# Scores of a chunked recurrence in column tiles of 64 tokens, with r placed and scores times v in one matmul per head

## The edit

- Levels 0 to 5 run in tiles of 64 tokens, one matmul for both heads of a pair: k of all 128 channels by 64 tokens as weights, and r placed in a tile `rbd` where each head's channels have columns of their own and the rest is zero. A chunk has 104 score matmuls, where it had 368.
- ScalarE places r for each of the seven levels, by two copies, ahead of TensorE and of VectorE's scaling of r.
- Masked copies cover six levels and tiles of 64 tokens; level 5 is no longer copied by ScalarE.
- Scores times v is one matmul per head with 128 weight columns, where it was four of 32.
- The two PSUM pairs become four single banks with other waits; the bonus sums move into one of them; work between the levels is moved a little.

```diff
-        LOW = 5
+        LOW = 6
 
         ident = sb("ident", [P, P])
-        masks = sb("masks", [P, LOW + 2, QUAD // 2], I32)
+        masks = sb("masks", [P, LOW + 2, HALF // 2], I32)
...
+        rbd = sb("rbd", [P, 2, CB, 2 * HALF])
         decays = sb("decays", [P, 2, CB * CHUNK])
-        near = sb("near", [P, H, QUAD])
+        near = sb("near", [P, H, HALF])
...
-        ps_a = [ps(f"a{n}", [P, 2, 512]) for n in range(2)]
+        ps_a = [ps(f"a{n}", [P, 512]) for n in range(4)]
...
-        LEVEL_USE, KEYS, TURNED = (0, 2, 3, 4, 6, 7, 8), 1, 5
-
-        def pair_of(parity, use):
-
-            return ps_a[(parity + use) % 2]
-
-        def by_bank(ap):
-
-            return ap.rearrange("p (j x o) r -> p j x o r", j=2, o=2)
+        LEVEL_USE, SUMS, KEYS, TURNED = (0, 4, 5, 6, 9, 10, 11), 1, 2, 7
+
+        def bank_of(use):
+
+            return ps_a[use % 4]
...
             def scale_r(i, parity, l):
 
-                dve.wait_ge(a_done.sem, a_done.now(i, l))
+                dve.wait_ge(rbd_done.sem, rbd_done.now(i, l))
...
-            def copy_level(i, parity, l):
+            def copy_level(i, l):
                 dve.wait_ge(a_done.sem, a_done.now(i, l))
-                if l == 3:
+                if l == 2:
                     dve.wait_ge(diag_done.sem, diag_done.now(i))
                 elif l:
                     dve.wait_ge(cp_done.sem, cp_done.now(i, l - 1))
@@ -1156,14 +1157,13 @@
                 hop(dve, passed)
                 dst = near[:].rearrange("p h (n u s) -> p h n u s", u=2, s=1 << l)[:, :, :, 1, :]
                 msk = masks[:, l, :].rearrange("p (n s) -> p n s", s=1 << l).unsqueeze(1)
-                bank = pair_of(parity, LEVEL_USE[l]).rearrange("p j (b r) -> p (j b) r", r=HEAD)[:, :, :QUAD // 2]
-                src = bank.rearrange("p h (n s) -> p h n s", s=1 << l)
+                src = bank_of(LEVEL_USE[l])[:].rearrange("p (h n s) -> p h n s", h=H, s=1 << l)
                 dve.copy_predicated(dst, msk.to_broadcast(dst.shape), src).then_inc(cp_done.sem, 1)
...
+                        copy_level(i, l)
                     if l == 0 and has(i, 2):
                         normed(i)
-                    if l == 1 and has(i, 3):
-                        y_low(i, parity)
                     if l == 1 and has(i, 1):
                         decay_state(i, parity)
-                    if l == 2 and has(i):
+                    if l == 1 and has(i):
                         copy_diagonal(i)
+                    if l == 2 and has(i, 3):
+                        y_low(i, parity)
                     if l == 3 and ahead:
-                        block_decays(i, pair, parity, 1, range(2))
+                        block_decays(i, pair, parity, 1, range(LEVELS))
                     if l == 4 and has(i, 1):
                         head_variances(i)
-                    if l == 5 and has(i, 2):
-                        gate(i)
                     if l == 5 and has(i, 1):
                         add_state(i, parity)
                     if l == 6 and ahead:
                         products(i, pair, parity, 1)
-                    if l == 6 and ahead:
-                        block_decays(i, pair, parity, 1, range(2, LEVELS))
+                    if l == 6 and has(i, 2):
+                        gate(i)
...
+            def place_r(i, parity, l):
+
+                if l:
+                    act.wait_ge(r_done.sem, r_done.now(i, l - 1))
+
+                if l >= 2:
+                    act.wait_ge(a_done.sem, a_done.now(i, l - 2))
+                else:
+                    act.wait_ge(a_done.sem, a_done.now(i - 1, LEVELS - 2 + l))
+                for j in range(2):
+                    rows = slice(HEAD * j, HEAD * j + HEAD)
+                    right = halves(rb[rows, parity], l)[:, :, :, 1, :]
+                    dst = rbd[rows, (l + parity) % 2, :, HALF * j:HALF * j + HALF]
+                    placed = act.copy(dst.rearrange("p b (n s) -> p b n s", s=1 << l), right)
+                placed.then_inc(rbd_done.sem, 1)
+
+            def place_first(i, pair, parity, of):
+                q = (parity + of) % 2
+                act.wait_ge(r_loaded[q], 16 * (use_of(pair, parity, of) + 1))
+                place_r(i + of, q, 0)
...
-                for q in range(P // QUAD):
-                    rows = slice(QUAD * q, QUAD * q + QUAD)
+                for q in range(2):
+                    rows = slice(HALF * q, HALF * q + HALF)
                     spread = act.copy(at[rows, parity, :, rows], near[rows, :, :])
                 spread.then_inc(near_done.sem, 1)
...
-            def copy_fifth(i, parity):
-                act.wait_ge(a_done.sem, a_done.now(i, 5))
-                act.wait_ge(o_done.sem, old(o_done, i, 2))
-                bank = pair_of(parity, LEVEL_USE[5]).rearrange("p j (x r) -> p j x r", r=P)[:, :, :, :QUAD]
-                for k in range(2):
-                    for odd in range(2):
-                        low = QUAD * (2 * k + odd)
-                        dst = by_bank(at[HALF * k:HALF * k + QUAD, parity, :, HALF * k + QUAD:HALF * k + 2 * QUAD])
-                        copied = act.copy(dst[:, :, :, odd], bank[low:low + QUAD])
-                copied.then_inc(wide_done.sem, 1)
-
             def copy_sixth(i, parity):
                 act.wait_ge(a_done.sem, a_done.now(i, 6))
-                bank = pair_of(parity, LEVEL_USE[6]).rearrange("p j (x r) -> p j x r", r=P)[:, :, :, :HALF]
+                act.wait_ge(o_done.sem, old(o_done, i, 2))
                 for odd in range(2):
-                    copied = act.copy(by_bank(at[:HALF, parity, :, HALF:])[:, :, :, odd],
-                                      bank[HALF * odd:HALF * odd + HALF])
+                    src = bank_of(LEVEL_USE[6])[HALF * odd:HALF * odd + HALF, :].rearrange(
+                        "p (x j r) -> p x j r", j=2, r=HALF)
+                    copied = act.copy(by_pair(at[:HALF, parity, :, HALF:])[:, :, odd], src)
...
             def body(i, pair, parity):
                 if has(i):
+                    place_r(i, parity, 1)
                     copy_sums(i)
                 if has(i, 1):
-                    copy_keys(i, parity)
+                    copy_keys(i)
                 if has(i, 3):
                     y_high(i, parity)
                 if has(i):
+                    place_r(i, parity, 2)
                     copy_turned(i)
+                    place_r(i, parity, 3)
+                    place_r(i, parity, 4)
                 if has(i, 1):
                     squares(i)
+                if has(i):
+                    place_r(i, parity, 5)
                 if has(i, 2):
-                    scale_norm(i, parity, 0)
-                    scale_norm(i, parity, 1)
+                    scale_norm(i, 0)
+                    scale_norm(i, 1)
+                if has(i):
+                    place_r(i, parity, 6)
+                if has(i, 1):
+                    root(i)
+                if has(i) and has(i, -1):
+                    place_first(i, pair, parity, 1)
...
-            def wait_pair(i, l):
+                pe.transpose(bank_of(SUMS)[:, CHUNK:CHUNK + P], turned[:], ident[:]).then_inc(d_done.sem, 1)
+
+            def wait_bank(i, l):
 
                 if l == 0:
-                    pe.wait_ge(wide_done.sem, wide_done.now(i - 1, 0))
+                    pe.wait_ge(yt_done.sem, old(yt_done, i, 3))
                 elif l == 2:
-                    pe.wait_ge(kt_copied.sem, kt_copied.now(i - 1))
-                elif l == 5 and has(i, 2):
-                    pe.wait_ge(yt_done.sem, yt_done.now(i - 2))
+                    pe.wait_ge(d_copied.sem, d_copied.now(i))
+                elif l == 3:
+                    pe.wait_ge(kt_copied.sem, kt_copied.now(i - 1, 0))
+                elif l == 6 and has(i, 2):
+                    pe.wait_ge(yt_done.sem, yt_done.now(i - 2, 0))
                 else:
-                    pe.wait_ge(cp_done.sem, cp_done.now(i, {1: 0, 3: 1, 4: 3, 5: 2, 6: 4}[l]))
+                    pe.wait_ge(cp_done.sem, cp_done.now(i, {1: 0, 4: 2, 5: 3, 6: 1}[l]))
 
             def level(i, pair, parity, l):
 
                 if l == 0:
                     pe.wait_ge(kw_loaded[parity], 32 * (pair + 1))
-                    pe.wait_ge(r_loaded[parity], 16 * (pair + 1))
                 else:
                     pe.wait_ge(k_done.sem, k_done.now(i, l - 1))
-                    pe.wait_ge(r_done.sem, r_done.now(i, l - 1))
-                wait_pair(i, l)
-                hop(pe, level_open)
-                bank = pair_of(parity, LEVEL_USE[l])
-                right = halves(rb[:, parity], l)[:, :, :, 1, :]
+                pe.wait_ge(rbd_done.sem, rbd_done.now(i, l))
+                wait_bank(i, l)
+                bank, placed = bank_of(LEVEL_USE[l]), rbd[:, (l + parity) % 2].rearrange("p b (j r) -> p b j r", j=2)
                 for b in range(CB):
-                    x, odd = divmod(b, 2)
                     if l < LOW:
```

(128 more changed lines are left out.)

8 lines of the change are left out of this document (1 added, 7 removed).

## The computation

```python
# r, k, v, w, g: [4096, 1024] from matmuls on mixed, normalized tokens; w = exp(-exp(dd)), g = silu(...)
def step(S, inputs):
    r_t, k_t, v_t, w_t = inputs
    kv = k_t[..., :, None] * v_t[..., None, :]
    out_t = jnp.einsum('bhn,bhnm->bhm', r_t, u[None, :, :, None] * kv + S)
    S = kv + w_t[..., :, None] * S
    return (S, out_t)
_, outs = jax.lax.scan(step, S0, (rh, kh, vh, wh))
out = (out - mean) * jax.lax.rsqrt(var + EPS)          # per head
out = out.reshape(Bq, Tq, Cq) * ln_gamma + ln_beta
return jnp.einsum('bta,ca->btc', out * g, W_o)
```

## Where the time went without the edit

| | before |
|---|---|
| median of the runs | 3697.69 us |
| the profiled execution: its own time, span | 3710.23 us, 3708.4 us |
| TensorE busy over the span | 3262.0 us (88%), 41,312 instructions |
| VectorE, ScalarE, GpSimd busy | 1869.6, 1022.5, 1072.9 us |
| TensorE, 2400 to 2800 us, in 40 slices of the page | 7 or 8 tenths busy |
| levels 5 and 6, TensorE busy in 2500 to 2700 us | 3.8 and 3.5 us |
| ScalarE busy in 2480 to 2800 us | 94.41 us |

### One profiled run, no edit

One profiled execution on the slowest core, in us unless ns is written; L12 is line 12 of the kernel. 1 busy time (PEld: TensorE's weight loads), 2 busy tenths in 40 slices (PEclk: granted clock), 3 DMA queues, 4 the chain that ended last, 5 costly groups with the idle time before them and its releaser, 6 DMA issues. The chain is left out here.

```text
span 3708.4 us, 98838 instructions
## 1 busy us (share of the span) xinstructions
PE 3262.0 (88%) x41312; PEld 2479.4 (67%) x41312; DVE 1869.6 (50%) x2545; ACT 1022.5 (28%) x1845; POOL 1072.9 (29%) x685
## 2 busy tenths in 40 slices
PE   6999599999999999889995788878778888859999
PEld 2222278888888888668884666666666666748887
DVE  6764354565456555454433655555555555533332
ACT  3553322222223222222211323223223223322221
POOL 1110143344433443233322323323223323202121
PEclk9998599999999999999996688888888888979999
DMA  6543453353335333333313333323333333232221
GB/s 198 166 142 101 124 166 123 120 169 126 125 121 171 123 122 123 115 120 122 120 68 94 115 94 95 107 89 100 91 92 96 100 94 98 83 114 85 85 90 68
DMA packets 332956, 422.28 MB, mean 114 GB/s; under 512 B 32792, under 2 KB 198040, under 8 KB 332600
## 3 DMA queue, kind: packets, MB, share of 16 engines
q1 hardware_dynamic: 332600, 416.80, 35.7%
HBM read 270.43 MB, written 144.71 MB: 112 GB/s over the span
## 5 line engine op out<-in xcount | busy, mean ns | idle before, releaser
L694 POOL TENSOR_TENSOR p_xx<-p_h 128x512 f32<-128x512 f32 x256 | 392.3, 1533 | 1042.0 <-DVE p_prod L746 872.4
L855 PE MATMUL p_out<-p_hi,p_whi 128*128 128x512 f32 x1536 | 604.2, 393 | 5.3 <-DVE p_wlo L733 5.3
L855 PE MATMUL p_out<-p_lo,p_whi 128*128 128x512 f32 x1536 | 605.0, 394 | 0.0
L855 PE MATMUL p_out<-p_hi,p_wlo 128*128 128x512 f32 x1536 | 604.2, 393 | 0.0
L1097 POOL TENSOR_TENSOR r_kb<-r_kb,r_decays 128x512 f32<-128x512 f32 x192 | 312.7, 1629 | 723.4 <-PE r_a L1433 586.8
L746 DVE SCALAR_TENSOR_TENSOR p_prod<-p_mix,p_maa,p_xx 128x512 f32<-128x512 f32 x256 | 192.1, 750 | 631.7 <-issue 463.3
L1433 PE MATMUL r_a<-r_rb,r_kb 64*32 64x16 f32 x20480 | 229.9, 197 | 197.5 <-issue 158.2
L1433 PEld LDWEIGHTS r_a<-r_rb,r_kb 64*32 64x32 f32 x20480 | 205.0, 116 | 296.5 <-issue 295.8
L1146 DVE TENSOR_TENSOR r_rb<-r_rb,r_decays 128x512 f32<-128x512 f32 x192 | 133.7, 696 | 490.1 <-PE r_a L1433 444.1
L807 ACT ACTIVATE p_stage<-p_out 128x512 f32<-128x512 f32 x256 | 153.1, 598 | 777.7 <-PE p_out L855 777.7
L738 DVE TENSOR_TENSOR p_lo<-p_xf,p_hi 128x512 fp32r<-128x512 f32 x256 | 365.0, 1434 | 0.2
(11 more groups left out here) (136 smaller groups left out, 5156.8 us busy)
## 6 DMA issues: line engine op xcount, KB each, us to landing
p_h<-hT SPq DMA_DIRECT2D x256, 256.5 KB, 2.9
p_factor<-in_factors SPq DMA_DIRECT2D x128, 256.0 KB, 2.8
n_x<-in_hidden SPq DMA_DIRECT2D x32, 512.0 KB, 6.1
hT<-n_h SPq DMA_DIRECT2D x64, 256.0 KB, 2.9
wT<-n_stage SPq DMA_DIRECT2D x64, 256.0 KB, 2.1
kT<-p_stage SPq DMA_DIRECT2D x64, 256.0 KB, 2.1
rT<-p_stage SPq DMA_DIRECT2D x64, 256.0 KB, 2.1
gT<-p_stage SPq DMA_DIRECT2D x64, 256.0 KB, 2.1
```

The costliest lines, as they stand in the source:

```text
L694: pool.tensor_tensor(xx[:, b % 2, :], h[:, b, 0:WIN], h[:, b, 1:WIN + 1], ALU.subtract).then_inc(xx_ready.sem, 1)
L855: mm = pe.matmul(ps_out[n % 4][:], left, right, start=b == 0 and xs is hi and ws is w_hi, stop=b == CB - 1 and xs is lo)
```

## Measured

Run time went down by 7.3%.

The kernel after takes 3429.74 us, the median of 4 runs (3429.06 to 3429.79), beside 3698.76 us before: ratio 0.9271, interval 0.9255 to 0.9287, 269 us less.

The account below looks back on a forecast made before the run. TensorE paces the recurrence's 32 chunks, 39.6 us each; scores and scores times v fall from 17.6 to 12.5 us, 5.1 less, taken as 6 with waits and clock: 32 x 6 = 192 us, so 3,505 us, between 3,425 and 3,600.

Parts of the forecast that it names:

- The forecast that the pauses for issue were the cost: TensorE's score matmuls, levels 0 to 4: 35.4 us busy and 29.0 us of issue waits in five chunks, 12.9 us per chunk.
- what follows from the end of the pauses: Recurrence on TensorE: fewer issue waits elsewhere (1.2 us of r times state), higher clock, some data waits; 5.1 becomes 6 us per chunk.
- The price of a score level: TensorE, levels 0 to 5: priced by the state product, 1.36 us for 32 records, so six levels cost 8.2 us.
- nothing is won: TensorE, scores times v: 32 records with 128 weight columns cost 3.3 us, like r times state, against 3.2 us before.
- The rival, a chain of mask copies, scaling and placement: Chain over two engines makes every level wait another 1.5 us: 42 us per chunk, 3,770 us; chance of slower 0.06.
- 5 to 7 us of other TensorE work between two levels: TensorE between levels: this other work stands against some 5 to 6 us of copy, scaling and placement.
- The expected 5 us more of VectorE work: VectorE per chunk: masked copies double in size, 6 x 1.1 and 2.2 us for the diagonal, about 5 us more.
- The doubled mask copies: VectorE's masked copies, six per chunk: 1.1 us each, from 0.55 us for 256 columns.

## Looking back

### Why the prediction was right in direction and range, and too small in size

**The main cause.** TensorE stood still for 7.9 of 40.0 us per chunk waiting for its own instructions, since the tiny score matmuls used them up faster than they were supplied (1,009 matmul records per chunk), and its clock was low behind these pauses. The change cuts the records to 385 per chunk; idle time goes to 0 and the mean granted clock from 0.85 to 1.00, a chunk takes 29.1 us, and the kernel 3429.74 in place of 3698.76 us. It is shown by a run of the kernel before with only the score matmuls of levels 0 to 4 changed, half as many with twice the weight columns and twice the columns of r (for half of the rows other scores are then kept than should be, by copies of the same cost): 3524.2 us against 3710.8, 0.9485 of before (0.9461 to 0.9510), about 70% of the gain, with idle time at 3.4 us and the clock at 0.89. Of its 6.1 us per chunk, 0.6 us are cheaper matmuls. And in the other direction: splitting the scores of the new kernel again, at equal busy time (7.0 against 6.9 us per chunk) and with scores times v in four parts in both, took 3464.81 us in place of 3400.56. That it was instructions that were waited for stands in the trace of the kernel before: from 2400 to 2800 us TensorE paused 57 times for more than 0.2 us, 78.0 us together, and every pause ended 1.2 to 2.6 us after a block of instructions had landed, half of them 1.33 to 1.49 us after it. From an instant chosen at random there, the last landing lies 1.07 to 3.43 us back in half of the cases.

**The forecast that the pauses for issue were the cost: right.** The prediction read 29.0 us of issue waits in five chunks and a level that stopped with 5 records to go, and expected them to end. They did, all 7.9 us per chunk; its sum held 5.8 of them, and part of the rest in the 0.9 us below.

**The step that was mis-sized: what follows from the end of the pauses.** The prediction netted 5.1 us per chunk from scores and scores times v and added 0.9 us for waits elsewhere and the clock, against some new waits for data, 6 us per chunk. In the steady stretch it was 10.9. Of that, 7.9 us are idle time; no new wait appeared on TensorE in that stretch. The other 3.0 us are busy time that fell from 32.1 to 29.1 us per chunk, though at full clock the scores and scores times v have about 2 us more work than before (8.0 against 7.7 us for the seven levels, 2 x 2.00 against 2 x 1.10 us for scores times v). So by this estimate the clock alone gave back about 5 us, most of it in work that the change doesn't touch: r times state, with the same instructions, fell from 32.9/10 = 3.3 to 29.9/13.8 = 2.2 us per chunk. That all of the work speeds up when the pauses end was given less than a microsecond; it should have been a term of its own. The first four of the 32 chunks gained nothing (139.5 us after, 139.2 before), hence 8.4 us as the mean of all.

**The price of a score level: the right shape, 1.4 us too high.** 8.2 us for six levels was taken from the update of the state, whose matmuls have the same shape, at a mixed clock; it was 94.3/13.8 = 6.8 us, as that clock went up too.

**Scores times v, "nothing is won": wrong, it is a loss.** The prediction priced a matmul of 128 weight columns by r times state, 3.3 us for 32 records. That one uses 64 rows and takes 1.11 us per 16 records; with 128 rows they take 2.00 us, and scores times v rose from 3.2 to 4.0 us per chunk, from 2.2 to 4.0 at full clock. The shapes of the two differ in the rows, and the price doesn't carry over. With this part alone undone the new kernel is faster, 3400.56 in place of 3429.74 us, and with this part alone added to the kernel before that one is slower, 3751.82 us, 1.0096 (1.0073 to 1.0118).

**The rival, a chain of mask copies, scaling and placement: it came about in the first chunks only, but it is near.** From 2000 to 2300 us TensorE waited 18.7 us for the placement of r, and not at all from 2400 to 2800 us. The prediction held it off by 5 to 7 us of other TensorE work between two levels. That was misread: in a chunk of the trace before, from 2519 to 2559 us, it is 2.8 to 2.9 us for four of the seven intervals and 3.2, 4.5 and 5.2 us for the others; after it is 2.7 to 3.7. What held the chain off is that scaling r waits for its placement and no longer for the matmuls. (The rival's time, 42 us per chunk and 3,770 us in all from another wait of 1.5 us at every level, doesn't come out of its own terms: 39.6 - 6 + 7 x 1.5 is 44.1 us.) The expected 5 us more of VectorE work were 0.2 us: 174.22/8.0 = 21.8 us per chunk before, 241.69/11.0 = 22.0 after. The doubled mask copies cost 0.92 us each, where 1.1 was expected, and the two large products of a chunk fell from 2.07 to 1.22 us each. Made to wait for the matmuls of its level as before, the scaling of r brought the kernel to 3506.88 us, 2.2% above the kernel after, with 20.1 us of waits for placement from 2400 to 2800 us. r running ahead of the levels keeps placement hidden; it is not where the main part of the gain came from, since the kernel before with half as many score matmuls reached 0.9485 without it.

**A first form of the cause that fell.** The new kernel fetches no instructions from 2400 to 2800 us, and it looked as if this were the point. Rolled over four chunks, TensorE's loop fetched 49 packets in that stretch, 3.6 per chunk, and the time was 3432.37 us, 0.9233 (0.9212 to 0.9253). Fetching costs next to nothing at this density: the 2.2 us left idle are four pauses, one per turn of the loop. With the period of a chunk from the trace:

| kernel, scores times v in four matmuls per head or in one | records per chunk | packets of instructions per chunk | us per chunk | idle | clock |
|---|---|---|---|---|---|
| before (v in four) | 1,009 | 9.0 | 40.0 | 7.9 | 0.85 |
| before, v in one | 913 | 7.9 | 40.6 | 5.3 | 0.80 |
| before, half as many score matmuls | 689 | 6.4 | 33.9 | 3.4 | 0.89 |
| after, v in four, scores split in two | 673 | 6.1 | 30.7 | 2.4 | 0.97 |
| after, v in four | 481 | 4.5 | 28.8 | 0.9 | 1.00 |
| after, loop over four chunks | 385 | 3.6 | 29.2 | 0.2 | 1.00 |
| after (v in one) | 385 | 0 | 29.1 | 0 | 1.00 |

A packet is 1.47 MB/90 = 16.3 KB before. The Trainium skill, page "Runtime: NRT & Kernel Launch", section "Instruction fetch mechanics", says that instructions are refilled in blocks of 16 KiB, 256 instructions, while the engine works on the present ones. The packets' size agrees. The same section of the Trainium skill holds that this fetch is hidden behind the rate at which instructions are issued; it was all but hidden at 3.6 packets per chunk, while at 9.0 there were 7.9 us of idle time, and there the measurement decides.

**How the blocks came too late, and what stays open.** Bursts run at full speed (127 records in 1.25 us) and then stop, and they go on behind the landing of a block. Before, a block of instructions went with 112 matmul records (1,009/9.0), so a burst of 128 used up more than one in about 1.3 us; but of the 90 blocks from 2400 to 2800 us no two began to move less than 2.19 us apart, each took 0.88 to 1.44 us, and TensorE, where it stood waiting, went on no sooner than 1.2 us behind the landing. One of these pauses: the block that began to move at 2531.80 us had landed at 2532.72, and TensorE, idle since 2531.93, went on at 2534.10. What sets the 1.2 us and the distance of 2.19 us is not shown. Nor is the last 30% of the gain told apart: the new kernel has fewer records still, but also other waits and another spacing of its bursts, and at nearly the same density the two flows are not alike (689 records per chunk with 3.4 us idle and 0.89, 673 with 2.4 us and 0.97).

### What to carry to other kernels

Where TensorE runs many small matmuls and idles for "issue", count instructions per microsecond before counting columns: half as many score matmuls, their own busy time only 0.6 us of 40 per chunk lower, gave 5.2% here, and the end of the pauses raised the clock for all other work too. Price each shape by a row with the same rows and columns, and test the halves of a change alone: one half here gave it all and the other took 29 us, 0.9%, back. Let an operation that only feeds the next stage run ahead of the matmuls, so that it doesn't start together with another engine's.

### What was not expected of the hardware

- A float32 matmul with 128 rows and 128 weight columns costs 2.00/16 = 0.125 us per record at 64 columns, one with 64 rows 1.11/16 = 0.069 us, where the two heads follow each other on the two halves of the rows; four with 128 rows and 32 weight columns take together 4 x 1.10/64 = 0.069 us.
- VectorE and GpSimd slow each other, and which one pays depends on who is first. Before, VectorE's scaling of r began 0.04 us ahead of GpSimd's scaling of k and took 693 ns, GpSimd's 1632; after, with r scaled at another time, they took 686 and 1192. With both released together again in the new kernel GpSimd mostly began 0.01 to 0.02 us ahead, and its scaling took 1124 ns, VectorE's 1501.
- A loop of TensorE with 770 matmul records for two chunks fetched nothing at all over 400 us; with 962 it fetched 62 packets.
- In TensorE's loop over four chunks, whose instructions were fetched, the turn of the loop cost a pause of 0.36 to 0.83 us, every 117 us; from 2400 to 2800 us there was no other.
